# Second layer of an MLP as seven block products in place of eight, for three of four token chunks

### Which function is being tuned?

```python
x = x + tanh(g_xattn[0]) * xattn(layernorm(x), ctx_1024, mask, Wq, bq, Wk, bk, Wfc, bfc)
x = x + tanh(g_ffn[0]) * ffn(layernorm(x), k0, k1, k2, s0, s1, s2)

def ffn(x, k0, k1, k2, s0, s1, s2):     # connections are +1 or -1
    h = concatenate([x, -x], -1)                         # 512 features
    h = relu(s0 * (h @ where(k0, 1., -1.))) * 2          # 512 -> 1024
    h = relu(s1 * (h @ where(k1, 1., -1.))) * 2          # 1024 -> 1024
    return s2 * (h @ where(k2, 1., -1.))                 # 1024 -> 256
```

### What does the change do?

For the chunks 1 to 3 the second layer is cut into 2 x 2 blocks (halves of the 1024 inputs and outputs, halves of the 512 tokens) and computed with seven block products in place of eight. The sums of weight blocks (S1 to S4, 16 GpSimd instructions of 128x512) are made once. The differences of activation blocks (T1 to T4) and the sums of products (C11 to C22) are made for each chunk in float32 on VectorE, split into high and low parts by ScalarE (high) and GpSimd (low), in instructions of 128x512 elements. All matmuls of both layers in these chunks have 256 columns. The next chunk's scores, transposes and values stand between the block products, and its normalised rows are transposed after the last of them. The scale of the layer-norm output is halved and a second weight piece is converted by ScalarE.

```diff
+Q = KH // 4
+UNIT = 2 * HALF
+N_SCALE = 2.0 ** 6
...
-        h1 = [sb(f"h1_{h}", [P, KH, CHUNK], f16) for h in ("hi", "lo")]
+        h1 = [sb(f"h1_{h}", [P, KH, HALF], f16) for h in ("hi", "lo")]
         h2 = [sb(f"h2_{h}", [P, KH, CHUNK], f16) for h in ("hi", "lo")]
+        def block_sb(name):
+            return [sb(f"{name}_{h}", [P, KH // 2, HALF], f16) for h in ("hi", "lo")]
+        operand = {"B11": [h[:, 0:KH // 2] for h in h1], "B21": [h[:, KH // 2:] for h in h1]}
+        operand.update({name: block_sb(name) for name in ("B22", "T1", "T2", "T3", "T4")})
+        f32_block = [P, KH // 2, HALF]
+        r11, r12, u3 = sb("r11", f32_block), sb("r12", f32_block), sb("u3", f32_block)
+        p1, u2 = sb("p1", f32_block), sb("u2", f32_block)
+        u4 = p1
+        diff = {name: sb(f"diff_{name}", f32_block) for name in ("T1", "T2", "T3", "T4")}
+        total = {"C11": r12, "C21": diff["T2"], "C22": diff["T3"], "C12": diff["T4"]}
+        S = {name: sb(name, [P, KH // 2, H // 2], f16) for name in ("S1", "S2", "S3", "S4")}
...
-        ACT_PIECES = (7,)
+        ACT_PIECES = (6, 7)
...
+        order = ("B11", "B12", "B22", "B21")
+        products = ("P1", "P2", "P6", "P7", "P4", "P5", "P3")
...
+            pool.wait_ge(W1_act_done, len(ACT_PIECES))
+            pool.wait_ge(W1_done, 2 * KH - len(ACT_PIECES))
+            first, second = W1[:, 0], W1[:, 1]
+            for k in range(KH // 2):
+                nc.gpsimd.tensor_tensor(S["S1"][:, k], second[:, k], second[:, KH // 2 + k],
+                                        ALU.add).then_inc(S_done["S1"], 1)
+            for k in range(KH // 2):
+                pool.wait_ge(S_done["S1"], k + 1)
+                nc.gpsimd.tensor_tensor(S["S2"][:, k], S["S1"][:, k], first[:, k],
+                                        ALU.subtract).then_inc(S_done["S2"], 1)
+            for k in range(KH // 2):
+                nc.gpsimd.tensor_tensor(S["S3"][:, k], first[:, k], second[:, k],
+                                        ALU.subtract).then_inc(S_done["S3"], 1)
+            for k in range(KH // 2):
+                pool.wait_ge(S_done["S2"], k + 1)
+                nc.gpsimd.tensor_tensor(S["S4"][:, k], first[:, KH // 2 + k], S["S2"][:, k],
+                                        ALU.subtract).then_inc(S_done["S4"], 1)
+            for c in range(1, NC):
+                hi, lo = operand["B11"]
+                for q in range(Q):
+                    pool.wait_ge(operand_hi["B11"], pair_count(c, q))
+                    nc.gpsimd.tensor_tensor(lo[:, pair(q)], r11[:, pair(q)], hi[:, pair(q)],
+                                            ALU.subtract).then_inc(operand_lo["B11"], 1)
+                for name in ("T2", "T3", "T4", "T1"):
+                    hi, lo = operand[name]
+                    for q in range(Q):
+                        pool.wait_ge(operand_hi[name], pair_count(c, q))
+                        nc.gpsimd.tensor_tensor(lo[:, pair(q)], diff[name][:, pair(q)], hi[:, pair(q)],
+                                                ALU.subtract).then_inc(operand_lo[name], 1)
+                for name in ("C11", "C21", "C22", "C12"):
+                    for u in range(Q):
+                        at = slice(None), out_pair(name, u), tokens_of(name)
+                        pool.wait_ge(total_relu[name], pair_count(c, u))
+                        nc.gpsimd.tensor_tensor(h2[1][at], total[name][:, pair(u)], h2[0][at],
+                                                ALU.subtract).then_inc(out_lo[name], 1)
...
+            def transformed_chunk(c, n):
+                def relu_block(dst, name, q):
+                    act.wait_ge(block_mm, block_count(c, name, q))
+                    return nc.scalar.activation(dst[:, pair(q)], block_ps(name, q), ACT.Relu)
+                def difference_hi(name):
+                    for q in range(Q):
+                        act.wait_ge(diff_done[name], pair_count(c, q))
+                        nc.scalar.activation(operand[name][0][:, pair(q)], diff[name][:, pair(q)],
+                                             ACT.Copy).then_inc(operand_hi[name], 1)
+                def keep_first_product(u):
+                    act.wait_ge(product_mm, product_count(c, "P1", u))
+                    nc.scalar.activation(p1[:, pair(u)], product_ps("P1", u), ACT.Copy).then_inc(p1_done, 1)
+                def split_total(name):
+                    for u in range(Q):
+                        act.wait_ge(total_done[name], pair_count(c, u))
+                        nc.scalar.activation(h2[0][:, out_pair(name, u), tokens_of(name)], total[name][:, pair(u)],
+                                             ACT.Relu).then_inc(out_hi[name], 1)
+                        nc.scalar.activation(total[name][:, pair(u)], total[name][:, pair(u)],
+                                             ACT.Relu).then_inc(total_relu[name], 1)
+                for q in range(Q):
+                    relu_block(r11, "B11", q).then_inc(relu_done, 1)
+                    act.wait_ge(relu_done, 4 * (c - 1) + q + 1)
+                    nc.scalar.activation(operand["B11"][0][:, pair(q)], r11[:, pair(q)],
+                                         ACT.Copy).then_inc(operand_hi["B11"], 1)
+                for q in range(Q):
+                    relu_block(r12, "B12", q).then_inc(relu_done, 1)
+                if n is not None:
+                    root(queries, n, both)
+                for name in ("B22", "B21"):
+                    for q in range(Q):
+                        relu_block(operand[name][0], name, q).then_inc(operand_hi[name], 1)
+                difference_hi("T2")
+                keep_first_product(0)
+                difference_hi("T3")
+                keep_first_product(1)
+                difference_hi("T4")
+                difference_hi("T1")
+                if n is not None:
+                    exponentials(n, both)
+                split_total("C11")
+                if n is not None:
+                    copy_probsT(n, both)
+                    root(norms, n, both)
+                for name in ("C21", "C22", "C12"):
+                    split_total(name)
+                if n is not None:
+                    split_hi(n, both)
...
+            def transformed_chunk(c, n):
+                def subtract(name, block, q, from_block):
+                    V.scalar_tensor_tensor(diff[name][:, pair(q)], block_ps(block, q), 0.0, from_block[:, pair(q)],
+                                           ALU.max, ALU.subtract).then_inc(diff_done[name], 1)
+                def block_lo(name, q):
+                    hi, lo = operand[name]
+                    V.scalar_tensor_tensor(lo[:, pair(q)], block_ps(name, q), 0.0, hi[:, pair(q)],
+                                           ALU.max, ALU.subtract).then_inc(operand_lo[name], 1)
+                def add(dst, name, u, kept):
+                    dve.wait_ge(product_mm, product_count(c, name, u))
+                    return V.tensor_tensor(dst[:, pair(u)], product_ps(name, u), kept[:, pair(u)], ALU.add)
+                if n is not None:
+                    dve.wait_ge(x_in[n], 16)
+                    variance(queries, n, both)
+                for q in range(Q):
+                    dve.wait_ge(relu_done, 4 * (c - 1) + 2 + q + 1)
+                    subtract("T1", "B12", q, r11)
+                for q in range(Q):
+                    dve.wait_ge(operand_hi["B22"], pair_count(c, q))
+                    subtract("T3", "B22", q, r12)
+                    dve.wait_ge(diff_done["T1"], pair_count(c, q))
+                    subtract("T2", "B22", q, diff["T1"])
+                    block_lo("B22", q)
+                for q in range(Q):
+                    dve.wait_ge(operand_hi["B21"], pair_count(c, q))
+                    dve.wait_ge(diff_done["T2"], pair_count(c, q))
+                    subtract("T4", "B21", q, diff["T2"])
+                    block_lo("B21", q)
+                if n is not None:
+                    softmax_max(n, both)
+                for u in range(Q):
+                    dve.wait_ge(p1_done, pair_count(c, u))
+                    add(total["C11"], "P2", u, p1).then_inc(total_done["C11"], 1)
+                for u in range(Q):
+                    add(u2, "P6", u, p1).then_inc(u2_done, 1)
+                scale_step = value_scale(n, both) if n is not None else None
+                for u in range(Q):
+                    dve.wait_ge(u2_done, pair_count(c, u))
+                    add(u3, "P7", u, u2).then_inc(u3_done, 1)
+                if n is not None:
+                    residual(n, both, scale_step)
+                for u in range(Q):
+                    dve.wait_ge(u3_done, pair_count(c, u))
+                    add(total["C21"], "P4", u, u3).then_inc(total_done["C21"], 1)
+                for u in range(Q):
+                    if n is not None:
+                        normalise(n, [u])
+                    add(total["C22"], "P5", u, u3).then_inc(total_done["C22"], 1)
```

(148 more changed lines are left out.)

### What does the profiler show before the change?

The page is one execution under the profiler, slowest core; times in us unless marked ns, Lnnn a source line. Parts: engine busy times, 40 slices in busy tenths (PEclk is TensorE's granted clock), DMA queues, the critical chain, the costliest instruction groups (busy, mean ns, idle before and its releaser), DMA issues.

```text
span 202.1 us, 3121 instructions
## 1 busy us (share of the span) xinstructions
PE 196.8 (97%) x1247; PEld 128.7 (64%) x1247; DVE 108.3 (54%) x296; ACT 64.2 (32%) x162; POOL 22.7 (11%) x45
## 2 busy tenths in 40 slices
PE   7889999999999999999999999999999999999994
PEld 3768788988888474554468474554468544444483
DVE  1776998678586786236442686137433561212131
ACT  3545541363423535311230544311140441112110
POOL 2596990000000000000000000000000000000000
PEclk9999999999999999999999999999999999999999
DMA  6999200000000200000000200000000200000002
GB/s 194 372 410 411 82 2 3 0 0 3 0 3 0 104 0 5 0 0 0 0 0 3 104 0 3 0 0 0 0 2 3 104 0 3 0 0 0 0 28 79
DMA packets 3903, 9.69 MB, mean 48 GB/s; under 512 B 433, under 2 KB 1329, under 8 KB 3889
## 3 DMA queue, kind: packets, MB, share of 16 engines
q1 hardware_dynamic: 3312, 8.44, 10.8%
q10 hardware_dynamic: 576, 1.05, 1.5%
HBM read 7.39 MB, written 2.10 MB: 47 GB/s over the span
## 4 chain that ended last, share of the span: by engine, by line
PE 90%; POOL 2%; DVE 2%; DMA 2%; ACT 1%; issue 1%; POOLq 0%; ACTq 0%; DVEq 0%
PE hid L717 55%; PE hid L682 12%; PE aux L762 10%; PE hid L762 4%; PE aux L663 3%; POOL W L308 2%; DMA wq_sb<-wq 2%; PE aux L640 2%; PE aux L675 2%; PE aux L655 1%; PE aux L770 1%; PE hid L780 0%; DVE x_sb L569 0%; DVE norms_stats L575 0%; PE hid L816 0%
## 5 line engine op out<-in xcount | busy, mean ns | idle before, releaser
L536 DVE SCALAR_TENSOR_TENSOR h_lo<-hid,h_hi 128x512 f16<-128x512 f32 (+1 forms) x78 | 44.9, 587 | 61.8 <-ACT h_hi L352 61.6
L352 ACT ACTIVATE h_hi<-hid 128x512 f16<-128x512 f32 (+1 forms) x78 | 39.4, 513 | 99.1 <-PE hid L717 71.0
L717 PE MATMUL hid<-h_hi,W 128*128 128x512 f16 (+1 forms) x320 | 64.4, 336 | 0.3 <-POOL W L308 0.3
L717 PE MATMUL hid<-h_lo,W 128*128 128x512 f16 (+1 forms) x320 | 61.9, 336 | 0.0
L717 PEld LDWEIGHTS hid<-h_lo,W 128*128 128x128 f16 x320 | 31.3, 98 | 23.6
L717 PEld LDWEIGHTS hid<-h_hi,W 128*128 128x128 f16 x320 | 31.9, 100 | 22.6 <-ACT h_hi L352 0.6
L682 PE MATMUL hid<-nT_lo,W 128*128 128x512 f16 (+1 forms) x76 | 19.1, 340 | 0.0
L682 PE MATMUL hid<-nT_hi,W 128*128 128x512 f16 (+1 forms) x68 | 18.1, 348 | 0.0
L762 PE MATMUL aux<-W,h_lo 128*128 128x256 f16 x96 | 12.4, 273 | 0.0
L762 PE MATMUL aux<-W,h_hi 128*128 128x256 f16 x96 | 12.4, 273 | 0.0
L560 DVE SCALAR_TENSOR_TENSOR x_sb<-aux,out_scale,x_sb 128x256 f32<-128x256 f32 x12 | 5.3, 480 | 12.3 <-PE aux L762 12.3
(11 more groups left out here) (123 smaller groups left out, 143.9 us busy)
## 6 DMA issues: line engine op xcount, KB each, us to landing
k_sb<-k SPq DMA_DIRECT2D x3, 512.0 KB, 8.2
xT_sb<-xT SPq DMA_DIRECT2D x3, 512.0 KB, 12.3
x_sb<-x SPq DMA_DIRECT2D x3, 512.0 KB, 11.6
out<-x_sb SPq DMA_DIRECT2D x3, 512.0 KB, 2.6
xT_sb<-xT SPq DMA_DIRECT2D x2, 256.0 KB, 6.2
out<-x_sb SPq DMA_DIRECT2D x4, 128.0 KB, 2.1
wfc_bfc_sb<-wfc_bfc ACTq DMA_DIRECT2D x1, 384.0 KB, 7.4
wkT_sb<-wkT ACTq DMA_DIRECT2D x1, 256.0 KB, 3.8
```

Of the source, the lines that this page charges most:

```text
L352: nc.scalar.activation(hi[:, n % KH, tokens], bank(part, n)[:, 0:width], ACT.Relu).then_inc(hi_done, 1)
L536: V.scalar_tensor_tensor(lo[:, n % KH, tokens], bank(part, n)[:, 0:width], 0.0, hi[:, n % KH, tokens], ALU.max, ALU.subtract).then_inc(lo_ ...
L717: return nc.tensor.matmul(bank(part, KH + m)[:, 0:width], W1[:, m // NF, k, m % NF * P:(m % NF + 1) * P], h1[i][:, k, tokens], start=(k == ...
```

### How long did it take before?

| what | value |
|---|---|
| time, median of 3 runs | 204.33 us (204.22 to 206.01) |
| the profiled execution: its time, its span | 203.99 us, 202.1 us |
| PE busy (matmul), PEld busy (weight load) | 196.8 us (97%), 128.7 us (64%) |
| VectorE, ScalarE, GpSimd busy | 108.3 us (54%), 64.2 us (32%), 22.7 us (11%) |
| chain that ended last, by engine | PE 90%, POOL 2%, DVE 2%, DMA 2%, ACT 1% |
| of that, second layer (L717), first layer (L682) | 55%, 12% |
| PE busy in every 10 us stretch from 70 to 190 us | 10.00 us, granted clock 1.00 |

### What was expected?

TensorE was taken to bound the three chunks. The terms, 9.6 - 5.4 - 2 - 1, left about 1.2 us gained, 203.1 us; the prediction was 203.0 us, with 199.5 to 208.5 us for 8 in 10.

### Faster or slower?

The edit cost 5.2% of the run time.

| | before | changed |
|---|---|---|
| time, median of 4 runs | 204.35 us | 215.39 us (214.63 to 216.11) |
| ratio | | 1.052, 95% interval 1.047 to 1.058 |
| span of the profiled execution | 202.1 us | 212.8 us |

The page of the changed kernel: engines, and TensorE's granted clock in 40 slices of 5.3 us.

A forecast was written before the change was run, and what follows sets the result against it.

The forecast's parts named there:

- GpSimd's low parts in each chunk: GpSimd in each chunk: 18 low parts at about 1.3 us each were said to fit its idle time.
- The slowing that the prediction did name: VectorE, ScalarE, GpSimd chain behind each chunk's last product: 2 to 3 us late, 209 us; slower by over 1% got 0.22.
- the second layer's columns, an eighth fewer: Second layer on TensorE: from 27.7 to 24.4 us, 3.2 us a chunk gained, 9.6 us in all.
- Waits for a bank at the first block products: Start of block products: B22's bank free after 8.5 us against 7 us of first layer; 2 us a chunk, last 1.4.
- The scores without wide matmuls between them: Next chunk's scores: 16 weight loads of 0.19 us stand almost bare, an estimated 1 us more in two chunks.
- VectorE late at the last sums: End of a chunk: VectorE grows to about 30 us a chunk and is late, about 1 us in two chunks.

### Why was the prediction wrong?

The prediction said 203.0 us, a gain of about 1 us, and gave 22% to a time over 1% slower. The kernel took 215.39 us. Two errors of opposite sign are in that: one large cost was not seen, and the costs that were seen were put too high.

**The step that failed: the sums of the weights were taken as free.** The change lets GpSimd add up blocks of the weights once, in sixteen instructions. The prediction counted GpSimd's low parts in each chunk as filling idle time, gave these sums no term and never laid them on the time line. They run from 29.6 to 47.3 us, in the first chunk, and a VectorE instruction of two elements per partition that met them stood for 19.78 us, until the last had ended. Queued behind it were the float16 low parts with which VectorE frees TensorE's PSUM banks. TensorE waited 16.84 us for them and then ran at half clock (granted 0.50) until about 53 us, which cost 2.2 us more. That is the main cause of the outcome: without the sums, with plain blocks of the weights in their place, the kernel took 195.45 us, with the same sums separated by gaps of about 0.12 us it took 198.66, and the kernel before with nothing but the sums added took 222.95, 18.7 us more than as it was.

**It was in the profile.** In the kernel before, a VectorE tensor_tensor of two elements with both inputs in SBUF stood for 2.68 us, from within one GpSimd conversion (0.76 us) to the end of the next (1.89 us); its group showed a mean of 1418 ns where the same operation on twice the elements took 160 ns in the later chunks (busy us, mean ns | idle before):

```profile
L450 DVE TENSOR_TENSOR norms_newton<-norms_guess 128x2 f32<-128x2 f32 x2 | 2.8, 1418 | 0.0
```

A mean that is too long for its shape, beside a busy GpSimd, was the warning, and this one had already gone past the end of one GpSimd instruction.

**Which VectorE instructions are held.** The traces show a tensor_scalar within SBUF (19.78 us) and a tensor_tensor with two SBUF inputs (20.41 us) held, while VectorE's instructions with one input in PSUM and one in SBUF kept to 0.68 us with GpSimd at work. The Trainium skill ("SBUF — State Buffer", section "Who interferes with whom") says that VectorE and GpSimd share one pair of SBUF ports as an exclusive lock, that a VectorE instruction with two SBUF inputs or in a two-port mode (a tensor_scalar within SBUF can be) contends, and that one with at most one SBUF input outside those modes does not. The traces agree with that. By the same section of the Trainium skill the pair is held for a whole instruction, and the other engine is blocked meanwhile. Here the measurement went further, since the loser stood through a conversion and sixteen sums of 1.14 us in a row. By that rule alone, as an estimate from the conversion's row, the hold would have ended with the conversion at the latest, after about 2 us.

**The slowing that the prediction did name** was in the wrong place: the last sums of products late in every chunk, 209 us. The chunks did not get slower. They went from 46.0 to 43.6 us.

**The costs inside the chunks were put too high.** Of the 9.6 us that the second layer's columns, an eighth fewer, give in three chunks, the prediction gave 8.4 back; the traces show 7.7 us kept, so 1.9 were given back. The kernel without the weight sums, at 195.45 us, lies below the stated range (199.5 to 208.5 us).

- Waits for a bank at the first block products, put at 2 us in two chunks and 1.4 in the last, were about 0.3 us: in chunk 1 the first product began at 91.33 us, the first layer had begun at 84.00 and takes 6.99. The prediction counted 8.5 us from the start of the first layer to the low part that frees the bank, with two VectorE differences (T1, 0.69 us each) behind ScalarE's copies and ahead of three more VectorE instructions. It took 7.3 us. VectorE made T1 from 87.99 us on, while ScalarE went on copying, and the chain that ended last, followed back from the first product, has just three VectorE instructions (start us, us; first VectorE's timeline, then the chain):

```profile
87.99 2.09 DVE L755 SCALAR_TENSOR_TENSOR diff_T<-hid,r 128x512 f32<-128x512 f32 x3 [1.19 <-ACT r L480]
...
87.47 0.97 ACT r L480 x2
...
88.87 0.50 ACT B_hi L480
...
89.39 1.29 DVE diff_T L755 x2
90.67 0.61 DVE B_lo L761
```

  A smaller part is that instructions behind one another overlap: VectorE's of 0.68 us start 0.60 us apart there. The prediction does not itemise its count, so how the 1.2 us divide is not shown.
- The scores without wide matmuls between them, put at 1 us more in two chunks, cost about 0.3 each: sixteen take 1.74 us (94.88 to 96.62), where in the kernel before they had added 0.18 to each of eight wide matmuls. Their weight loads, at 0.19 us a piece, did not stand one behind the other.
- VectorE late at the last sums, put at 1 us in two chunks, cost nothing: the transposes begin at 119.75 and 163.37 us, right behind the last product.

**What stays open.** Why VectorE came in at some ends of a GpSimd instruction without a gap and at none of those in the sixteen sums, the runs do not tell. Between eight low parts of 1.16 us in a row in chunk 1 it was held for one at a time. In the kernel before, four VectorE instructions between 23.80 and 26.51 us each ended with one GpSimd conversion of 0.76 us, and the one at 27.95 stood through the end of one and all of the next. So the gaps end the long hold, but what lets a hold pass from one GpSimd instruction to the next is not shown.

### What carries over to other kernels?

Before work is given to an idle GpSimd, lay it on the time line and look at which VectorE instructions work within SBUF in that stretch, however small; a run of GpSimd instructions without gaps can hold one of them, and all that is queued behind it, until the run ends. Break such a run up: a wait of each instruction on the one before it cost 0.12 us a piece and turned 215.4 us into 198.7. And count a chain over several engines along what each instruction waits for: two instructions of 0.69 us that the prediction put in series ran beside another engine's. On one engine take the distance from start to start (0.60 us for VectorE's instructions of 0.68 us).

### What did the runs show of the hardware that was not expected?

- One VectorE instruction of 128x2 elements was held for 19.78 us (20.41 us in the kernel before with the sums added), through a weight conversion and sixteen sums on GpSimd, and ended within 0.02 us of the last.
- Sixteen weight loads and matmuls of float32 with 77 columns ran in 1.74 us, 0.109 us each, though a single load is shown with 0.19 us.
- After standing still for 17 us TensorE began again, at 48.31 us, at half its clock (granted 0.50) and was back at full clock from about 53 us on; that cost 2.2 us beside the wait.
